# Two elementwise sums of a graph-attention stage, each issued as four blocks of 128x128

### What does this kernel compute?

```python
def gnn(h, adj, W, a):
    Wh = jnp.matmul(h, W)
    s1 = jnp.einsum('bnf,f->bn', Wh, a[:128, 0])
    s2 = jnp.einsum('bnf,f->bn', Wh, a[128:, 0])
    e = jax.nn.leaky_relu(s1[:, :, None] + s2[:, None, :], negative_slope=0.2)
    attention = jax.nn.softmax(jnp.where(adj > 0, e, NEG_BIG), axis=2)
    return jax.nn.elu(jnp.matmul(attention, Wh))

def ffn(x, gate_w, gate_b, w1, w2, w3):
    probs = jax.nn.softmax(jnp.einsum('bsd,de->bse', x, gate_w) + gate_b, axis=-1)
    top_probs, top_idx = jax.lax.top_k(probs, 2)
    top_probs = top_probs / jnp.sum(top_probs, axis=-1, keepdims=True)
    dispatch = jnp.sum(jax.nn.one_hot(top_idx, 16) * top_probs[..., None], axis=-2)
    hidden = jax.nn.silu(jnp.einsum('bsd,edh->bseh', x, w1)) * jnp.einsum('bsd,edh->bseh', x, w2)
    return jnp.einsum('bseo,bse->bso', jnp.einsum('bseh,eho->bseo', hidden, w3), dispatch)

x = x + gnn(layernorm(x), adj, gnn_W, gnn_a)          # x: 64 x 128 x 128, float32
x = x + ffn(layernorm(x), gate_w, gate_b, w1, w2, w3)
```

### What was edited?

`positive_part` and `x2_of` issue their sum over four blocks of 128x128 in place of one of 128x512; the semaphore is raised by the last of the four.

```diff
+    PART = 1
...
             def positive_part(g):
                 dve.wait_ge(v_done, g + 1)
                 wait(dve, x2_done, g)
-                nc.vector.scalar_tensor_tensor(quarters(pre), quarters(v1m), -1.0, group(x_all, g), ALU.max, ALU.add)\
-                    .then_inc(pre_done, 1)
+                for q in range(0, Q, PART):
+                    at = slice(q, q + PART)
+                    last = nc.vector.scalar_tensor_tensor(quarters(pre)[:, at], quarters(v1m)[:, at], -1.0, group(x_all, g)[:, at],
+                                                          ALU.max, ALU.add)
+                last.then_inc(pre_done, 1)
 
             def x2_of(g):
                 dve.wait_ge(exp_done, g + 1)
                 dve.wait_ge(pre_done, g + 1)
-                nc.vector.scalar_tensor_tensor(group(x_all, g), quarters(exp_v), 1.0, quarters(pre), ALU.min, ALU.add)\
-                    .then_inc(x2_done, 1)
+                for q in range(0, Q, PART):
+                    at = slice(q, q + PART)
+                    last = nc.vector.scalar_tensor_tensor(group(x_all, g)[:, at], quarters(exp_v)[:, at], 1.0, quarters(pre)[:, at],
+                                                          ALU.min, ALU.add)
+                last.then_inc(x2_done, 1)
```

### What does the profiler show before the change?

The page is one execution under the profiler, slowest core; times in us unless marked ns, Lnnn a source line. Parts: engine busy times, 40 slices in busy tenths (PEclk is TensorE's granted clock), DMA queues, the critical chain, the costliest instruction groups (busy, mean ns, idle before and its releaser), DMA issues.

```text
span 391.7 us, 11362 instructions
## 1 busy us (share of the span) xinstructions
PE 356.1 (91%) x2518; PEld 297.5 (76%) x2518; DVE 320.8 (82%) x1584; ACT 262.8 (67%) x842; POOL 269.0 (69%) x286
## 2 busy tenths in 40 slices
PE   6899999999999969899979999999999999999900
PEld 3687778787878857788858888888888888888800
DVE  4989999999998997797747777777866998898962
ACT  2599998999989834465635555555577777777700
POOL 2005777777777777777777777777777777777770
PEclk9999999999999985999989999999999999999975
DMA  8943656543534432365324433333377375756653
GB/s 214 270 143 122 169 144 189 145 126 117 147 106 129 108 84 76 88 160 115 92 76 115 113 104 103 104 91 102 99 247 266 96 237 159 214 164 185 204 169 107
DMA packets 69121, 55.80 MB, mean 142 GB/s; under 512 B 9240, under 2 KB 62624, under 8 KB 69058
## 3 DMA queue, kind: packets, MB, share of 16 engines
q1 hardware_dynamic: 60386, 38.09, 35.8%
q0 software_dynamic: 8672, 17.00, 12.9%
HBM read 32.73 MB, written 23.29 MB: 143 GB/s over the span
## 4 chain that ended last, share of the span: by engine, by line
PE 54%; DVE 3%; POOL 3%; DMA 2%; issue 2%; ACT 0%; POOLq 0%; DVEq 0%; SPq 0%; ACTq 0%
PE bank L735 25%; PE bank L706 16%; PE bank L726 8%; PE bank L716 4%; POOL expert_results L538 2%; POOL dispatched_rows L527 1%; DMA work<-expert_results 1%; DMA dispatched_rows<-x_all,pos 1%; DVE x_all L1320 1%; DMA expert_results<-y,dest 1%; DMA rows<-dispatched_rows 0%; PE bank L632 0%; DVE x_stats L1138 0%; DVE top_i L1242 0%; DVE logits_of L1226 0%
## 5 line engine op out<-in xcount | busy, mean ns | idle before, releaser
L527 POOL DMA_INDIRECT dispatched_rows<-x_all,pos x128 | 126.9, 991 | 69.1 <-issue 34.1
L538 POOL DMA_INDIRECT expert_results<-y,dest x143 | 140.1, 980 | 43.6 <-issue 33.2
L735 PE MATMUL bank<-w_split,xT_hi 128*128 x286 | 127.0, 444 | 1.2 <-DVE xT_lo L1353 1.2
L944 ACT ACTIVATE silu<-bank,rows 128x256 f32<-128x256 f32 x143 | 67.8, 474 | 73.6 <-PE bank L735 73.6
L1333 DVE SCALAR_TENSOR_TENSOR hid<-bank,rows,silu 128x256 f32<-128x256 f32 x143 | 69.1, 483 | 42.7 <-ACT silu L944 37.0
L706 PE MATMUL bank<-w3s,hidT 128*128 x572 | 89.5, 279 | 1.0 <-DVE end_i L1548 1.0
L706 PEld LDWEIGHTS bank<-w3s,hidT 128*128 128x128 f32 x572 | 75.9, 192 | 15.6 <-issue 3.3
L735 PEld LDWEIGHTS bank<-w_split,xT_hi 128*128 128x128 f32 x286 | 55.2, 193 | 8.2 <-issue 1.4
L735 PE MATMUL bank<-w_split,xT_lo 128*128 x143 | 57.6, 403 | 0.0
L726 PE MATMUL bank<-ident,hid 128*128 128x128 f32 x286 | 55.4, 276 | 0.0
L1320 DVE SCALAR_TENSOR_TENSOR x_all<-work,gate,x_all 128x128 f32<-128x128 f32 x128 | 38.3, 346 | 8.0 <-DMA work<-expert_results 7.8
(11 more groups left out here) (157 smaller groups left out, 613.1 us busy)
## 6 DMA issues: line engine op xcount, KB each, us to landing
rows<-dispatched_rows SPq DMA_DIRECT2D x143, 65.5 KB
work<-expert_results SPq DMA_DIRECT2D x14, 512.0 KB, 6.1
x_all<-in_x SPq DMA_DIRECT2D x16, 256.0 KB, 4.5
work<-in_adj SPq DMA_DIRECT2D x16, 256.0 KB
w_raw<-in_L_ffn_w SPq DMA_DIRECT2D x32, 128.0 KB
out<-x_all SPq DMA_DIRECT2D x7, 512.0 KB
expert_results<-y,dest POOLq DMA_INDIRECT x143, 2.4
w3s<-in_L_ffn_w SPq DMA_DIRECT2D x16, 128.0 KB
```

The lines of the kernel that those rows point to most:

```text
L527: nc.gpsimd.indirect_dma_start(out=rows_dram, out_offset=bass.IndirectOffsetOnAxis(ap=pos[:, g, k, q:q + 1].bitcast(U32), axis=0), in_=x_a ...
L538: nc.gpsimd.indirect_dma_start(out=result_dram, out_offset=bass.IndirectOffsetOnAxis(ap=dest[:, n:n + 1].bitcast(U32), axis=0), in_=y_at(n ...
L735: last = nc.tensor.matmul(mlp_ps[n % 2][:, :], rows_part[:, n % 2, :], w[:, w_part:w_part + 2 * H], start=(k == 0), stop=(k == 2))
L944: nc.scalar.activation(silu[:, n % 2, :], mlp_ps[n % 2][:, 0:H], ACT.Silu, scale=rows_at(n, RSTD, RSTD + 1)).then_inc(silu_done, 1)
```

### How long did it take before?

| | before |
|---|---|
| time, median of 3 runs | 392.99 us |
| profiled execution | 393.46 us |
| its span, first to last instruction | 391.7 us |
| TensorE matmul, busy | 356.1 us (91%) |
| VectorE, busy | 320.8 us (82%) |
| ScalarE, busy | 262.8 us (67%) |
| GpSimd, busy | 269.0 us (69%) |
| VectorE busy, 60 to 110 us | 9.83, 9.93, 9.89, 9.96 and 9.90 of each 10 us |
| GpSimd busy, 60 to 110 us | 7.10, 7.60, 7.87, 7.56 and 7.56 of each 10 us |

### What did the forecast say?

The prediction took GpSimd's back-to-back indirect DMAs to set the end: +1.6 us from waits for VectorE, -1.0 us from shorter scatter hold-ups, +0.6 us in all, so 393.6 us, within 392.0 to 395.2 us.

### Did it help?

Slower: a run takes 0.9% more time than it did.

The change made the kernel slower: 396.67 us (median of 6 runs, 396.18 to 397.23) against 393.14 us (median of 6), a ratio of 1.009 with a 95% interval from 1.0077 to 1.0102. That is 3.5 us, where 0.6 us was forecast, and it lies outside the forecast range. The span went from 391.7 to 395.0 us. VectorE was busy for 327.5 us in place of 320.8, GpSimd for 269.1 in place of 269.0.

What follows compares the result with a forecast made beforehand.

Steps and rivals of the forecast that it cites:

- GpSimd sets the end: Whole kernel: GpSimd goes between indirect DMAs from 32.43 to 381.53 us, idle nearly only for 0.30 us of issue each.
- Each sum costs VectorE 0.2 us more: VectorE's sums: four blocks take about 0.8 us against 0.60 for one instruction; 32 sums add 6.4 us to VectorE.
- GpSimd is some 1.6 us late at the fourth group's first scatter: GpSimd's wait at 65.02 us, behind 10 sums: +2.0 us, of which VectorE's short waits take up about 0.4.
- From then on VectorE runs ahead and the further delay is absorbed: After the wait at 65.02 us: VectorE runs ahead of the scatters, so its further delay costs GpSimd nothing.
- About 1.0 us comes back after 65 us: Scatters after 65 us: one-block sums hold GpSimd up for less, returning about 1.0 of some 4.0 us beyond 0.96 each.
- A scatter that begins while a sum runs takes longer: Scatter at 55.81 us: it began during a 128x512 sum and took 1.41 us instead of the usual 0.96.

### Why was the prediction right or wrong?

The main cause of the 3.5 us: with the sums in blocks, VectorE has the row numbers (`pos`) and first choices that the scatters need ready later, and GpSimd, whose 271 indirect DMAs otherwise follow each other with 0.30 us of issue between them to the end of the kernel, waits for them. It starts the fifth group's scatters 2.13 us later (77.94 us, before 75.81), and nothing behind them makes that good. With blocks in the first seven of the 16 groups alone the waits were the same and the kernel was 2.7 us slower; with blocks in the last nine alone no wait was added, and it was 0.7 us slower. With whole sums and 0.19 us of memsets behind each it was 2.8 us slower.

The four waits ahead of the second to the fifth group grew by 3.07 us (0.57, 1.46, 2.30 and 0.75 us idle, where it was 0.30, 0.37, 1.04 and 0.30), and the first scatter came 0.22 us later; against this the 32 scatters of the first four groups took 1.2 us less. The other 1.2 us of the 3.3 by which the last DMA issue is later came behind 78 us, from longer scatters (1.0 us) and results (0.2 us), and its cause is open: from the fifth group's first scatter to the last issue all four kernels of the experiments, two of them with whole sums throughout, took 0.9 to 1.6 us longer than the one trace of the kernel before.

- GpSimd sets the end: right. After the first scatter it had, but for these four waits, no idle time beyond some 0.30 us ahead of each DMA, and its last issue came 3.31 us later, as the end did (span 395.0 us, before 391.7). TensorE's weights for the second stage came 5.8 us later (149.34 us, before 143.56), and this cost nothing by itself: in the kernel with blocks in the last nine groups they came 2.3 us later too, counted from the first scatter, and GpSimd waited no longer than before.
- Each sum costs VectorE 0.2 us more: right, 0.80 us in place of 0.60.
- GpSimd is some 1.6 us late at the fourth group's first scatter, after VectorE's own short waits have taken up 0.4 us of the 2.0 us that ten sums add: mis-sized. It was 1.93 us late. The first group's waits did take up 0.4 us (its row numbers came 0.2 us later behind three sums), but VectorE lost more than the sums elsewhere: between the row numbers of the second group (0.66 us late) and those of the third (1.51 us late) the delay grew by 0.85 us, and only two sums, 0.4 us, stand there. A mask took 0.10 us longer to the next instruction, an idle time of 0.17 us ("issue") is new, and the wait of 0.26 us for ScalarE took nothing up: at 47.69 us before and 48.44 us after it was as long, because ScalarE itself waits for VectorE there (0.30 us before, 0.59 after).
- From then on VectorE runs ahead and the further delay is absorbed: missed by one group. The fifth group's first choice, which stands behind 13 sums, was done at 74.40 us before, while the fourth group's scatters still ran; after, it was done at 77.16 us, as the last of these ended at 77.18, and cost another 0.45 us. Only from the sixth group on does the statement hold.
- About 1.0 us comes back after 65 us because a short sum holds a scatter up for less: this step failed, and with it the forecast, which without it would have been 394.6 us and still too low. In place of 1.0 us back, 0.93 us more was lost: 1.93 us late at the fourth group, 0.45 at the fifth and 0.93 from longer scatters and results make the 3.31 us at the last issue. The size of 1.0 us stood on no row. A gain was there, but too early to count: the 24 scatters of the first three groups took 0.93 us less, and the next waits for VectorE took that up.

A scatter that begins while a sum runs takes longer, as the prediction had it, but splitting did not remove this. A sum on VectorE before, and the scatter that GpSimd began during it:

```profile
72.73 0.68 DVE L1212 SCALAR_TENSOR_TENSOR work<-work,x_all 128x512 f32<-128x512 f32 x1
```

```profile
72.79 1.46 POOL L527 DMA_INDIRECT dispatched_rows<-x_all,pos  x1 [0.30 <-issue]
```

The same after, with the sum in four blocks:

```profile
93.76 0.88 DVE L1224 SCALAR_TENSOR_TENSOR x_all<-work 128x128 f32<-128x128 f32 x4
```

```profile
93.94 1.52 POOL L528 DMA_INDIRECT dispatched_rows<-x_all,pos  x1 [0.30 <-DVE x_all L1263]
```

Before, the sum ran on for 0.54 us after the scatter began (72.73 + 0.60 - 72.79), and the scatter took 0.50 us beyond its usual 0.96. After, the four blocks ran on for 0.62 us, and the scatter took 0.56 us more: it was held to the end of the fourth block, not of the one that it met. Before, all 11 scatters that began 0.06 to 0.47 us after a sum took longer, by what was left of the sum to within some 0.1 us; after, 5 of 10 such scatters were held to the end of the fourth block, and 5 got through with 0.11 us or less. Fewer were held, each for longer. The Trainium skill says that VectorE and GpSimd share a pair of SBUF ports under an exclusive lock, that an instruction of VectorE with two inputs in SBUF contends with a GpSimd instruction that reads SBUF, and infers that a `tensor_tensor` takes only the pair's read side, where the descriptor generation of a GpSimd DMA needs its write side (SBUF — State Buffer, "Who interferes with whom"). The trace shows that a sum with two inputs in SBUF did hold GpSimd's indirect DMAs, 1.46 us in place of 0.96, and here the measurement decides; which step of the DMA was held is not shown.

From the fifth group on the scatters took 3.2 us beyond 0.957 us each, against 2.2 before. That cannot be put down to the blocks with these runs: it was 3.1 us in both kernels with whole sums and memsets, 2.7 with whole sums from the eighth group on, and 3.3 with blocks from the eighth group on. It probably moves with how the scatters' starts fall between VectorE's sums, which no run varied by itself.

### What carries over to other kernels?

Here GpSimd, at a busy share of 69%, set the end, because it went from one DMA to the next without a pause: look for such an engine whatever its busy share. Work put on another engine then costs by how much it delays a start that the first one waits for; with blocks in the last nine groups alone no start was delayed so, and 0.7 us was lost in place of 2.7. So list the few rows with a longer idle time than the usual, count the added work ahead of each, and go on to the next rows too, since a delay can turn a wait that just did not show into one that does. Read the delay from the start times and not from the idle times: the waits here grew by 3.07 us, while the start behind them was 2.13 us late. Splitting an instruction of a full engine cost 0.067 us for each instruction more, and it does not by itself let a neighbour in: 5 of 10 scatters were held over all four pieces.

### What did the runs show of the hardware that was not expected?

- Four block sums back to back can hold a scatter like one sum of 0.80 us: 1.52 us in place of 0.96. With blocks in the last nine groups alone, a scatter that began 0.04 us after the first of four blocks took 1.67 us.
- A scatter that had waited for `pos` started 0.27 to 0.30 us after it was done (53.01 us to 53.29 before, 54.53 to 54.80 after). One that had waited for the first choice, the second of two waits in a row, started 0.78 us after it: 64.24 to 65.02 us before, 66.17 to 66.95 and 77.16 to 77.94 us after. Why is open.
- Three memsets of one column behind a sum cost VectorE some 0.03 us together (0.63 us in place of 0.60 to its next work), though each is recorded at 59 ns; two of 128x112 cost 0.19 us.
